# Graph attention with 8 heads: TensorE's program as one loop over single heads

### Which function is being tuned?

```
h = (x @ W.T + b).reshape(N, H, DH).transpose(1, 0, 2)      # N 6144, 8 heads of 64
a = einsum('hnd,hdk->hnk', h, aw)
scores = leaky_relu(a[:, :, 0][:, :, None] + a[:, :, 1][:, None, :], 0.2)
scores = where(mask, scores, NEG)                           # mask = adj > 0, 6144 x 6144
p = where(mask, softmax(scores, axis=2), 0.0)
out = einsum('hij,hjd->hid', p, h)
x = layernorm(x + out)
```

### Which lines change?

TensorE's loop now has 48 turns of one frame. The slot of `vals` is `f & 1`, computed in a register, so that the first 16 tiles of a frame address `vals` by a register too. The two semaphores for loaded `vals` become one, which counts all loads; SyncE waits for the load before, ahead of starting the next one. Other engines' programs stay as they are.

```diff
-    vals_loaded = [sem(f"vals_loaded{k}") for k in range(2)]
+    vals_loaded = sem("vals_loaded")
...
             def load_values(head, slot):
                 sp.dma_start(vals[:, slot, :, :], t["values"][bass.ds(head, 1)].rearrange("o p t c -> (o p) t c")
-                             ).then_inc(vals_loaded[slot], 16)
+                             ).then_inc(vals_loaded, 16)
...
                         if isinstance(c, int) and c == 0:
                             for k in range(2):
                                 sp.wait_ge(vals_stored[k], 16 * HEADS // 2)
+                        sp.wait_ge(vals_loaded, (f + 1) * 16)
                         load_values(0 if isinstance(h, int) and h == HEADS - 1 else h + 1, 1 - h_odd)
...
                     sp.wait_ge(rests_split, (f + 1) * PIECES + 2)
-                    sp.sem_inc(vals_loaded[1 - h_odd], 16)
+                    sp.sem_inc(vals_loaded, 16)
...
-            sp.sem_inc(vals_loaded[0], 16)
+            sp.sem_inc(vals_loaded, 16)
...
-            def head(f, h_odd):
-                pe.wait_ge(vals_loaded[h_odd], slot_count(f, h_odd, 2))
+            with pe.Fori(0, frames) as f:
+                h_odd = f & 1
+                pe.wait_ge(vals_loaded, (f + 1) * 16)
                 for k in range(GROUP):
                     tile(f, h_odd, 0, k)
                 with pe.Fori(1, GROUPS) as g:
                     for k in range(GROUP):
                         tile(f, h_odd, g, k)
-
-            with pe.Fori(0, frames // 2) as n:
-                for k in range(2):
-                    head(n * 2 + k, k)
```

### What does the profiler show before the change?

How to read it: one execution, slowest core, us unless ns; L and a number is a source line. 1 busy time by engine, 2 the same in 40 slices (tenths; PEclk the granted TensorE clock), 3 DMA queues, 4 the chain that set the end, 5 groups by cost and what they waited for, 6 DMA issues and landing times.

```text
span 2609.5 us, 93280 instructions
## 1 busy us (share of the span) xinstructions
PE 2340.8 (90%) x37251; PEld 2225.2 (85%) x37251; DVE 2242.1 (86%) x1999; ACT 1857.9 (71%) x1948; POOL 1639.9 (63%) x980
## 2 busy tenths in 40 slices
PE   8978798898898998988998988988999988989985
PEld 3437798898898998888998888988988988988985
DVE  5769797898888988988988988988888988988984
ACT  3327787886877876877876877876877876855664
POOL 5656788884755655665655665655665655755653
PEclk9988898999999999999999999999999999999997
DMA  8863555540534420544431544430443431210100
GB/s 287 293 220 114 168 157 152 168 134 35 198 120 131 148 90 35 181 132 129 139 107 36 174 136 126 143 107 35 163 147 122 145 109 35 107 59 35 42 27 33
DMA packets 140328, 320.95 MB, mean 123 GB/s; under 512 B 51312, under 2 KB 76272, under 8 KB 132336
## 3 DMA queue, kind: packets, MB, share of 16 engines
q1 hardware_dynamic: 131376, 278.49, 33.2%
q10 hardware_dynamic: 8640, 37.75, 4.1%
HBM read 278.07 MB, written 38.14 MB: 121 GB/s over the span
## 4 chain that ended last, share of the span: by engine, by line
PE 58%; issue 14%; POOL 8%; ACT 7%; DMA 3%; DVE 1%; SPq 0%; ACTq 0%; POOLq 0%; DVEq 0%
PE acc L848 29%; PE acc L850 29%; POOL word L732 4%; ACT word L575 2%; DVE word L678 1%; DMA raw<-adj_t_dram 1%; ACT word L578 1%; POOL vals L739 1%; POOL y_piece L746 1%; POOL res L780 1%; DMA h_piece<-h_dram 1%; ACT mask_bytes_odd L567 1%; DMA out_dram<-res 1%; ACT junk L607 0%; ACT junk L598 0%
## 5 line engine op out<-in xcount | busy, mean ns | idle before, releaser
L848 PE MATMUL acc<-vals,word 128*128 (+1 forms) x18432 | 2165.2, 223 | 125.9 <-issue 76.7
L850 PE MATMUL acc<-vals,word 128*128 (+1 forms) x18432 | 2164.2, 223 | 83.2 <-issue 83.2
L848 PEld LDWEIGHTS acc<-vals,word 128*128 128x128 bf16 x18432 | 1828.8, 99 | 141.4 <-issue 133.6
L850 PEld LDWEIGHTS acc<-vals,word 128*128 128x128 f16 x18432 | 1834.3, 100 | 88.2 <-issue 88.2
L678 DVE SCALAR_TENSOR_TENSOR word<-s_ps,r_word,mask_bytes_even 128x1024 f32<-128x1024 f32 x864 | 1050.0, 1277 | 138.2 <-PE acc L850 134.6
L678 DVE SCALAR_TENSOR_TENSOR word<-s_ps,r_word,mask_bytes_odd 128x1024 f32<-128x1024 f32 x864 | 1049.7, 1277 | 127.3 <-PE acc L850 126.3
L575 ACT ACTIVATE word<-s_sb,neg_r_word 128x1024 f32<-128x1024 f32 x576 | 658.7, 1144 | 309.6 <-PE acc L850 307.9
L732 POOL TENSOR_TENSOR word<-word,mask_bf_odd 128x1024 f32<-128x1024 f32 x288 | 616.7, 2144 | 365.1 <-ACT word L578 363.0
L732 POOL TENSOR_TENSOR word<-word,mask_bf_even 128x1024 f32<-128x1024 f32 x288 | 616.1, 2143 | 311.0 <-ACT word L578 301.5
L578 ACT ACTIVATE word<-word,r_word 128x1024 f32<-128x1024 f32 x576 | 662.9, 1151 | 58.8 <-ACT word L575 4.9
L350 PE MATMUL ps_h<-w_t,x_t 128*128 128x512 f32 x384 | 168.3, 600 | 11.5 <-DMA w_t<-w_t_dram 7.2
(11 more groups left out here) (63 smaller groups left out, 523.9 us busy)
## 6 DMA issues: line engine op xcount, KB each, us to landing
raw<-adj_t_dram SPq DMA_DIRECT2D x240, 512.0 KB, 3.8
vals<-values_dram SPq DMA_DIRECT2D x40, 1560.0 KB, 6.6
raw<-adj_t_dram ACTq DMA_DIRECT2D x48, 512.0 KB, 5.7
s_sb<-s_rows_dram SPq DMA_DIRECT2D x48, 512.0 KB, 4.9
values_dram<-vals SPq DMA_DIRECT2D x8, 1560.0 KB, 6.5
x_t<-x_t_dram SPq DMA_DIRECT2D x48, 256.0 KB, 5.9
h_dram<-h ACTq DMA_DIRECT2D x12, 1024.0 KB, 7.8
res<-x_dram SPq DMA_DIRECT2D x6, 2048.0 KB, 10.0
```

The costliest lines, as they stand in the source:

```text
L848: nc.tensor.matmul(out, hi[:, i * P:(i + 1) * P], v, start=first and place == 0, stop=False, skip_group_check=True)
L850: last = nc.tensor.matmul(out, lo[:, i * P:(i + 1) * P], v, start=False, stop=True, skip_group_check=True)
```

### What were the times without the change?

| | |
|---|---|
| device time, median of 3 | 2611.14 us |
| span of the profiled execution | 2609.5 us |
| TensorE matmuls busy | 2340.8 us, 90% |
| VectorE busy | 2242.1 us, 86% |
| ScalarE busy | 1857.9 us, 71% |
| GpSimd busy | 1639.9 us, 63% |
| mean granted TensorE clock | 0.950 |

### What did the forecast say?

With TensorE's stalls gone, VectorE was to set the pace: 92.8 us in two heads, 4.5 less, times 24 is 108 us, taken as about 100 for hidden parts. Predicted 2512 us, 8 times in 10 between 2492 and 2575.

### What happened to the run time?

The kernel now needs 7.7% less time.

The changed kernel takes 2410.44 us (median of 4, 2409.63 to 2412.57), against 2610.03 us for the kernel before: a ratio of 0.9235, with a 95% interval from 0.9222 to 0.9248. That is 200 us less, twice what was forecast.

A forecast was written before the change was run, and what follows sets the result against it.

The forecast's parts named there:

- The main cause: TensorE's two-head loop: stalls at the outer back jump look like code being fetched (262 blocks of 16 KB); halving the code ends them.
- The code of 32 tiles may be dropped too, and the stalls double: TensorE's outer jump: 32 tiles still dropped, stalls come 48 times, a head takes 53 us, kernel near 2810 us; slower 0.17.
- Once in two frames about 10 us are lost, 87.3 + 10 = 97.3: TensorE's outer back jump: stalls of 2.94 and 4.00 us, then some 5.6 us of lower clock, about 10 us in two heads.
- VectorE then sets the pace, 36 x 1.277 = 46.0 us a frame, so only 4.5 us are won in two frames: Two-head loop without stalls: VectorE's 46.0 plus about 0.4 us a head, 92.8 us in two heads, 4.5 less.
- The first chunk and the chunk borders hide part: First chunk's heads also wait for GpSimd (35.1 us in all), border work hides part: about 100 us won, not 108.
- The register sums for the parity and the single semaphore are off the path: TensorE's loop: the added register sums and the one semaphore for loaded vals are off the path.

### Why was the prediction right about the cause and wrong about the size?

**The main cause.** TensorE's program jumped back over more code than the engine keeps. At such a jump it stood twice, 2.94 and then 4.00 us in the one read from the kernel before, and then ran at a low clock for some microseconds (0.11 us a matmul instead of 0.057). The change shortens the span of that jump from 64 to 32 tiles of code (1024 to 512 matmuls), which stays. The queue that carries code brought 262 blocks before and 5 after, and 159.9 us of waits for issue in the accumulating matmuls are gone, with 50.6 us of slower matmuls; less 16.5 us of a new wait for the accumulators to be emptied, that is nearly the whole gain of 200 us. With everything else of the change kept and only the loop put back to two frames in a turn, the kernel took 2613.2 us (ratio 1.0, 0.9987 to 1.0014). With the old loop and half the matmuls left out, so that its 64 tiles had 512 matmuls of code, no stall was left and 5 blocks were fetched; with half the matmuls left out but three frames in a turn, 768 matmuls of code, the stalls were there again, so it was the length of the code and not the lighter work that took them away.

**"The code of 32 tiles may be dropped too, and the stalls double": not so, but the danger was near.** The prediction gave this a chance of 0.17 and 2810 us. It did not happen at 32 tiles. It did at 48: the changed kernel with its inner loop written out took 2843.7 us. Nothing on record before the run said on which side of the limit 32 tiles lie, so that they stay was a well-placed bet and not a result of the working. The block counts show how it goes ("f16 parts left out" marks kernels with half the matmuls). Matmuls between the outer jumps, number of returns and blocks fetched in the whole execution were:

| matmuls in a turn | frames in a turn | returns | blocks fetched | as first turn + returns |
|---|---|---|---|---|
| 256 (f16 parts left out) | 1 | 47 | 3 | 3 + 0 |
| 512 (f16 parts left out) | 2 | 23 | 5 | 5 + 0 |
| 512 (the change) | 1 | 47 | 5 | 5 + 0 |
| 768 (f16 parts left out) | 3 | 15 | 142 | 7 + 15 x 9 |
| 768 (written out) | 1 | 47 | 430 | 7 + 47 x 9 |
| 1024 (before) | 2 | 23 | 262 | 9 + 23 x 11 |
| 1536 | 3 | 15 | 238 | 13 + 15 x 15 |

Every 256 matmuls add two blocks. The last column is a split that fits all totals, and 142 was worked out by it before its run. For the kernel before, the trace shows the split itself. These are the code queue's packets in the windows 207:262, 262:307, 307:362 and 362:410, which are about the four frames of the first two turns: 9 blocks, then 11.

```profile
q8 instruction: 5, 0.08, 0.7%
...
q8 instruction: 4, 0.07, 0.5%
...
q8 instruction: 7, 0.11, 0.8%
...
q8 instruction: 4, 0.07, 0.5%
```

So with 512 matmuls in a turn nothing is fetched after the first turn, and with 768 or more the loop's code is fetched again at every return, with two blocks more than in the first turn. Why two more was not shown. They come in the turn's first frame (7 blocks against 5), so one reading is that the loop's first two blocks were already there when the first turn began; blocks read ahead past the loop's end, pushing its beginning out, are another.

The Trainium skill (Runtime: NRT & Kernel Launch, Instruction fetch mechanics) gives TensorE 128 KiB of instruction memory, filled in blocks of 16 KiB in order, and says that a jump out of the current window of two pages waits for a fetch of its target. A wait at such a jump is what the trace shows too. The sizes don't agree with the runs: the return over 512 matmuls, four blocks by two for every 256, is longer than two pages and fetched nothing, and 768 matmuls, little over six blocks, would fit into 128 KiB and did not stay.

**"Once in two frames about 10 us are lost, 87.3 + 10 = 97.3": right.** Here are a window of the kernel before and one of the changed kernel, each about as long as a chunk of four pairs of frames. The columns are the window, its length, the busy us of TensorE's matmuls, its weight loads, VectorE, ScalarE and GpSimd with counts, the granted clock, the DMA share and GB/s:

```profile
1036.00:1429.00 393.00, 359.67 (x6147) 356.27 (x6145) 350.26 (x298) 303.89 (x316) 238.68 (x136) 0.96 0.37 120
```

```profile
956.00:1316.00 360.00, 353.88 (x6174) 351.90 (x6172) 349.29 (x298) 302.16 (x316) 239.13 (x136) 1.00 0.40 129
```

From the first matmul of one chunk to that of the next, the four middle chunks took 393.2 to 396.3 us before and 358.2 to 359.9 us after: 35.7 us less on the mean, 8.9 for each pair of frames. In the middle of a chunk a pair that took 97.2 us takes 88.0 now, which is 2 x 43.6 us of matmuls and 0.8. What was lost at a jump was won almost whole. TensorE's busy time in the windows above went from 359.67 of 393.00 us to 353.88 of 360.00, and the clock from 0.96 to 1.00.

**"VectorE then sets the pace, 36 x 1.277 = 46.0 us a frame, so only 4.5 us are won in two frames": this step failed.** 1.277 us is the mean duration of one instruction, and the sum took it for the distance between two. Consecutive instructions overlap in the trace. The row that the prediction stood on showed it: 864 of them were busy for 1050.0 us together, 1.215 us each, not 1.277. VectorE's timeline has runs without idle time (start, length, and the count at the end); two from the changed kernel, then one from the changed kernel without the matmuls of the f16 parts, in which VectorE and not TensorE sets the pace (the last run is cut off by its window, 1150:1200):

```profile
1148.80 23.05 DVE L653 SCALAR_TENSOR_TENSOR word<-s_ps,r_word,mask_bytes_even 128x1024 f32<-128x1024 f32 x19
...
1178.32 21.81 DVE L653 SCALAR_TENSOR_TENSOR word<-s_ps,r_word,mask_bytes_even 128x1024 f32<-128x1024 f32 x18
...
1165.43 35.80 DVE L653 SCALAR_TENSOR_TENSOR word<-s_ps,r_word,mask_bytes_even 128x1024 f32<-128x1024 f32 x30
```

Between the starts of 19 words lie (23.05 - 1.28) / 18 = 1.209 us in the changed kernel, and (35.80 - 1.28) / 29 = 1.190 us at VectorE's own pace. The second makes 36 x 1.190 = 42.8 us a frame, and two frames in the middle of a chunk took 85.94 us there, 43.0 each, with VectorE busy all the time. So VectorE's floor is 43.0 us and not 46.0, below TensorE's 43.6, and in the changed kernel it is TensorE that sets the pace: its frames in the middle of a chunk take 44.0 us, and between 1040 and 1180 us it waits for 0.6 us in all. Two frames take 88.0 us where the prediction had 92.8, and the gain in them is 9.2 us (97.2 to 88.0) and not 4.5. The prediction treated matmuls rightly, by the distance of their starts (0.057 us, not the 0.223 us that one lasts), and VectorE wrongly, by its duration. The whole time says the same: without half of the matmuls the kernel took 2371.9 us, and by 46.0 us a frame it could not have come below 48 x 46.0 + 204 = 2412, where 204 us is the stretch ahead of the first accumulating matmul.

**"The first chunk and the chunk borders hide part": true of the first chunk, by a few us, and not of the borders.** The first chunk took 406.4 us before and 381.2 after, 25.2 us less where a middle chunk lost 35.7. It has one return fewer, about 9 us, so most of the difference is not hiding; but three returns at 8.9 us and one more stall at its end would be some 30 us, and 25 were won. GpSimd's words still make TensorE wait, for 30.8 us in all against 35.1 before. Pairs of frames at a chunk border became 8 to 10 us shorter, as much as others.

**"The register sums for the parity and the single semaphore are off the path": right,** as far as the loop over two frames shows: with it and all else of the change the ratio to the kernel before was 1.0.

### What carries over to other kernels?

Look at the blocks on the instruction queue and divide by a loop's returns: 262 blocks for 24 turns said that the loop's code was fetched anew each time, and half the body made the cost vanish. Shorten the code between back jumps until it stays, by turning a parity that is fixed in the code into a register; once it stays, fewer or more jumps made no difference that was measured (24 and 48 turns both took 2371 to 2372 us with half the matmuls, where TensorE has time to spare). If it can't be made to stay, make it longer and jump less often: three frames in a turn took 2541.7 us where two took 2613.2 and one, too long by itself, 2843.7.

To find the floor that VectorE will set when a stall of TensorE goes, take the distance between starts of its instructions where it never waits, or busy time over count, and not the mean duration times the count, which was 7% too high here (1.277 against 1.190 us).

### What did the runs show of the hardware that was not expected?

- How much of TensorE's code stays has a limit between 512 and 768 matmuls (each with its weight load) in a turn. With 512 nothing was fetched again in 47 returns (5 blocks of 16 KB in all). With 768 the code was fetched anew at each return, 9 blocks a time. Nothing between the two was tried.
- A return with a miss costs 8.7 to 9.2 us in this kernel, and not one stall but mostly two. They stand before the first matmul of the turn and before the 17th or 18th: 3.23 us, then 16 matmuls, then 3.08 us in the run with the frame written out. Why there are two stays open.
- The granted clock was 0.62 in the 10 us around and behind the second stall, against 1.00 ahead of the first. At 0.11 us a matmul instead of 0.057, as in the kernel before at 1214.5 to 1219.8 us, that is the lower of TensorE's two levels, 1.2 GHz.
- The stall is felt even when TensorE is idle a third of the time: with half of the matmuls left out it still cost 4.9 us a return.
